# Scores of the first attention layer from fp16 halves, with the inverse row sums spread by GpSimd

### Which function is being tuned?

```python
q, k, v = heads(z @ Wq), heads(z @ Wk), heads(z @ Wv)     # z = layernorm(x); 8 heads of 32
scores = einsum('bhnd,bhmd->bhnm', q, k) / sqrt(32)
attn = softmax(where(adj, scores, -inf), axis=-1)
out = einsum('bhnm,bhmd->bhnd', attn, v)
x = x + relu(out) @ Wo
# then: gates of a routed layer (8 Sinkhorn rounds, top 32 tokens of each of 8 experts),
# a second graph attention, and a mixture of 8 experts
```

### Which lines change?

1. ScalarE writes q and k (times 64) as fp16 `q_hi` and `k_hi` instead of fp32 `qT` and `kT`. VectorE then makes `q_lo` and `k_lo` with two more `low_part` instructions of 128x512 and sets `qk_lo_kept`. `scores` sums three fp16 products a head, with the two heads taking turns: 12 matmuls a block.
2. VectorE takes the reciprocal of the 128x16 sums alone; a GpSimd copy spreads it to `rinv_wide`; turn_sums waits for this copy (`rinv_spread`).
3. On VectorE the probability copy `keep_probs(p, q, 2)` moves from the end of a frame to behind the first row maximum of the next, and `first_norm` moves from behind the fourth row maximum to the end of the frame.
4. At the end of the loop TensorE runs one half in the last but one frame, no longer behind the wait for `rinvT_kept`; two behind the output projection of the last frame, and one ahead of the last gates. ScalarE keeps the first two results (`keep_xl`) together in the last frame.

```diff
-        qT = pair("qT", [P, KD, N])
-        kT = pair("kT", [P, KD, N])
+        q_hi, q_lo, k_hi, k_lo = (pair(s, [P, KD, N], F16) for s in ("q_hi", "q_lo", "k_hi", "k_lo"))
...
+                if has(-1):
+                    p, q = near(i, g, -1)
+                    pool.wait_ge(rinv1_ready.sem, rinv1_ready.now(p, q + 1))
...
+                    nc.gpsimd.tensor_copy(rinv_wide[:, :, :].rearrange("p t (h d) -> p (t h) d", d=DK),
+                                          rinv[q][:, :].unsqueeze(2).broadcast_to([P, NT * NH, DK]))\
+                        .then_inc(rinv_spread.sem, 1)
...
-                    nc.scalar.activation(qT[h][:, :, :], big4(0)[:, 0:KD, :], ACT.Copy, scale=QSCALE / SPLIT ** 4)
-                    nc.scalar.copy(kT[h][:, :, :], big4(0)[:, KD:2 * KD, :]).then_inc(q_kept.sem, 1)
+                    nc.scalar.activation(q_hi[h][:, :, :], big4(0)[:, 0:KD, :], ACT.Copy, scale=QSCALE / SPLIT)
+                    nc.scalar.activation(k_hi[h][:, :, :], big4(0)[:, KD:2 * KD, :], ACT.Copy, scale=1 / SPLIT)\
+                        .then_inc(q_kept.sem, 1)
...
-                if has(-2) and not has(0):
-                    keep_xl(0 if has(-1) else 1)
+                if has(-2) and not has(-1):
+                    keep_xl(0)
+                    keep_xl(1)
...
                     for t in range(NT):
-                        for b in range(2):
...
-                                                   qT[g][at:at + DK, c, t * P:t * P + P], kT[g][at:at + DK, c, :],
-                                                   start=True, stop=True)
+                        for n, (qp, kp) in enumerate(((q_hi, k_hi), (q_hi, k_lo), (q_lo, k_hi))):
+                            for b in range(2):
...
+                                                       qp[g][at:at + DK, c, t * P:t * P + P], kp[g][at:at + DK, c, :],
+                                                       start=(n == 0), stop=(n == 2))
...
-                    pe.wait_ge(rinv1_ready.sem, rinv1_ready.now(p, q + 1))
+                    pe.wait_ge(rinv_spread.sem, rinv_spread.now(p, q + 1))
...
+                    if not has(-1):
+                        pe.wait_ge(rinvT_kept.sem, rinvT_kept.now(i - 1, g + 1))
+                        halves(1, 2)
...
-                        pe.wait_ge(rinvT_kept.sem, rinvT_kept.now(p, q + 1))
-                        halves(0, 2)
+                        halves(0, 1)
                 elif has(-2):
-                    halves(2, 2)
+                    halves(3, 1)
...
-                    pe.wait_ge(q_kept.sem, q_kept.now(j, h + 1))
+                    pe.wait_ge(qk_lo_kept.sem, qk_lo_kept.now(j, h + 1))
...
                     row_max1(0)
+                if has(-1):
+                    keep_probs(p, q, 2)
...
-                    nc.vector.reciprocal(rinv_wide[:, :, :].rearrange("p t (h d) -> p (t h) d", d=DK),
-                                         rowsum[q][:, :].unsqueeze(2).broadcast_to([P, NT * NH, DK]))                        .then_inc(rinv1_ready.sem, 1)
+                    nc.vector.reciprocal(rinv[q][:, :], rowsum[q][:, :]).then_inc(rinv1_ready.sem, 1)
+                if has(1):
+                    v.wait_ge(q_kept.sem, q_kept.now(j, h + 1))
+                    low_part(q_lo[h][:, :, :], big4(0)[:, 0:KD, :], q_hi[h][:, :, :], QSCALE / SPLIT)
+                    low_part(k_lo[h][:, :, :], big4(0)[:, KD:2 * KD, :], k_hi[h][:, :, :], 1 / SPLIT)\
+                        .then_inc(qk_lo_kept.sem, 1)
...
-                if has(2):
-                    first_norm()
...
-                if has(0):
-                    keep_probs(i, g, 2)
...
+                if has(2):
+                    first_norm()
```

More of the change, by code:

```diff
@@ L320, in bass_gnn_ffn_stack @@
         (mask_ready, z_ready, z_turned, zT_ready, zT_lo_ready, var_ready, rstd_ready, z2_ready, z2_turned, z2T_ready,
-         z2T_lo_ready, var2_ready, rstd2_ready, qk_made, q_kept, v_made, v_kept, o_made, rinv1_ready, rinv_turned,
+         z2T_lo_ready, var2_ready, rstd2_ready, qk_made, q_kept, qk_lo_kept, v_made, v_kept, o_made, rinv1_ready, rinv_spread, rinv_turned,
          rinvT_kept, oT_ready, y_made, x1_ready, gates_made, gates_kept) = (event(s, 2) for s in (
             "mask_ready", "z_ready", "z_turned", "zT_ready", "zT_lo_ready", "var_ready", "rstd_ready", "z2_ready",
-            "z2_turned", "z2T_ready", "z2T_lo_ready", "var2_ready", "rstd2_ready", "qk_made", "q_kept", "v_made",
-            "v_kept", "o_made", "rinv1_ready", "rinv_turned", "rinvT_kept", "oT_ready", "y_made", "x1_ready", "gates_made",
+            "z2_turned", "z2T_ready", "z2T_lo_ready", "var2_ready", "rstd2_ready", "qk_made", "q_kept", "qk_lo_kept", "v_made",
+            "v_kept", "o_made", "rinv1_ready", "rinv_spread", "rinv_turned", "rinvT_kept", "oT_ready", "y_made", "x1_ready", "gates_made",
             "gates_kept"))
@@ L567, in frame @@
                     inverse_root1(i - 1, g, var2_ready, rstd2_ready)
+                if has(-1):
+                    p, q = near(i, g, -1)
+                    pool.wait_ge(rinv1_ready.sem, rinv1_ready.now(p, q + 1))
+                    if has(-2):
+                        pool.wait_ge(rinv_turned.sem, rinv_turned.now(i - 1, g + 1))
+                    apart(pool)
+                    nc.gpsimd.tensor_copy(rinv_wide[:, :, :].rearrange("p t (h d) -> p (t h) d", d=DK),
+                                          rinv[q][:, :].unsqueeze(2).broadcast_to([P, NT * NH, DK]))\
+                        .then_inc(rinv_spread.sem, 1)
                 if has(2):
@@ L955, in scores @@
                     for t in range(NT):
-                        for b in range(2):
-                            c, at = (2 * u + b) // HC, (2 * u + b) % HC * DK
-                            ins = nc.tensor.matmul(big[at_big][:, b, t * N:t * N + N],
-                                                   qT[g][at:at + DK, c, t * P:t * P + P], kT[g][at:at + DK, c, :],
-                                                   start=True, stop=True)
+                        for n, (qp, kp) in enumerate(((q_hi, k_hi), (q_hi, k_lo), (q_lo, k_hi))):
+                            for b in range(2):
+                                c, at = (2 * u + b) // HC, (2 * u + b) % HC * DK
+                                ins = nc.tensor.matmul(big[at_big][:, b, t * N:t * N + N],
+                                                       qp[g][at:at + DK, c, t * P:t * P + P], kp[g][at:at + DK, c, :],
+                                                       start=(n == 0), stop=(n == 2))
                     ins.then_inc(scores_made.sem, 1)
@@ L1342, in row_max1 @@
                                                              big4(0 if u == 0 else 1)[:, k, :],
-                                                             mask_nm[g][:, k % 2, :], -1.0, -2 * MASKED,
+                                                             mask_nm[g][:, k % 2, :], -SPLIT ** -2, -2 * MASKED,
                                                              ALU.add, ALU.min, negmax[g][:, u, k:k + 1])
@@ L1357, in frame @@
                     row_max1(0)
+                if has(-1):
+                    keep_probs(p, q, 2)
+                if has(0):
                     row_max1(1)
```

### What did one profiled run look like?

The page is one execution under the profiler, slowest core; times in us unless marked ns, Lnnn a source line. Parts: engine busy times, 40 slices in busy tenths (PEclk is TensorE's granted clock), DMA queues, the critical chain, the costliest instruction groups (busy, mean ns, idle before and its releaser), DMA issues.

```text
span 1567.0 us, 33996 instructions
## 1 busy us (share of the span) xinstructions
PE 1462.4 (93%) x10342; PEld 1012.7 (65%) x10342; DVE 1255.8 (80%) x3985; ACT 1093.6 (70%) x3183; POOL 462.0 (29%) x318
## 2 busy tenths in 40 slices
PE   6899999999999997897679999999999999999997
PEld 4677777777777774443356666666666666666663
DVE  6899999999999985872038888888888888888886
ACT  4677778787777783432477777777777777777761
POOL 2111112111112110022434435435435335345320
PEclk9999999999999999999889999999999999999999
DMA  4122222222222213975612222222222222222200
GB/s 134 50 68 80 67 74 67 80 71 77 67 74 67 68 55 111 301 196 170 209 56 75 74 81 81 74 81 81 74 81 80 75 81 72 78 86 65 64 15 20
DMA packets 108302, 136.20 MB, mean 87 GB/s; under 512 B 16938, under 2 KB 78410, under 8 KB 107996
## 3 DMA queue, kind: packets, MB, share of 16 engines
q1 hardware_dynamic: 86172, 109.46, 22.2%
q10 hardware_dynamic: 21440, 24.52, 5.0%
q0 software_dynamic: 640, 1.60, 0.3%
HBM read 91.84 MB, written 43.71 MB: 86 GB/s over the span
## 4 chain that ended last, share of the span: by engine, by line
PE 36%; DVE 9%; issue 3%; ACT 1%; DMA 1%; POOL 1%; DVEq 0%; ACTq 0%; POOLq 0%
PE big L1123 16%; PE big L902 8%; PE work L902 7%; DVE x L1631 3%; PE turn L1139 2%; DVE acc L1605 1%; PE big L896 1%; DVE x L1627 1%; DVE z L1272 1%; DVE stats L1262 1%; PE big L1156 1%; PE big L1192 1%; DMA xl_dram<-xl,dest_u 1%; DVE mv L1266 0%; PE work L1212 0%
## 5 line engine op out<-in xcount | busy, mean ns | idle before, releaser
L1605 DVE SCALAR_TENSOR_TENSOR acc<-big,coef_low,acc 128x256 f32<-128x256 f32 x448 | 216.7, 484 | 47.8 <-PE big L1123 33.2
L721 ACT ACTIVATE probs<-masked,negmax 128x256 f32<-128x256 f32 x512 | 254.0, 507 | 0.0
L554 POOL TENSOR_TENSOR rstd<-var,minus_half 128x2 f32<-128x2 f32 x96 | 67.8, 707 | 554.5 <-DVE var L1268 554.5
L1341 DVE CUSTOM_DVE_ANT_0 masked<-big,mask_nm 128x256 f32<-128x256 f32 x512 | 183.6, 420 | 12.7 <-PE big L958 4.3
L666 POOL TENSOR_TENSOR wide_masked<-wide,mask_ds 128x1024 f32<-128x1024 f32 x64 | 184.7, 2910 | 21.2 <-POOL mask_ds L611 8.8
L1123 PE MATMUL big<-ew_hi,z_hi 128*128 128x512 f16 x512 | 153.0, 380 | 0.4 <-DVE acc L1605 0.3
L1123 PE MATMUL big<-ew_lo,z_hi 128*128 128x512 f16 x512 | 152.8, 380 | 0.0
L1123 PE MATMUL big<-ew_hi,z_lo 128*128 128x512 f16 x512 | 152.8, 380 | 0.0
L958 PE MATMUL big<-kT,qT 32*128 32x256 f32 x1024 | 144.8, 402 | 1.2 <-ACT v L758 1.0
L653 POOL TENSOR_TENSOR masked<-wide,mask_ds 128x512 f32<-128x512 f32 x32 | 40.6, 1270 | 343.1 <-ACT wide L862 343.1
L969 PE MATMUL turn<-ident,probs 128*128 128x128 f32 x1024 | 136.0, 276 | 0.6 <-ACT probsT L686 0.3
(11 more groups left out here) (260 smaller groups left out, 3193.7 us busy)
## 6 DMA issues: line engine op xcount, KB each, us to landing
xl_dram<-xl ACTq DMA_DIRECT2D x27, 520.0 KB, 5.1
xl<-xl_dram SPq DMA_DIRECT2D x27, 520.0 KB, 3.5
wide<-asrc_dram SPq DMA_DIRECT2D x27, 512.0 KB, 3.9
x_in<-in_x_dram SPq DMA_DIRECT2D x32, 256.0 KB, 2.7
adj_in<-in_adj_dram SPq DMA_DIRECT2D x32, 256.0 KB, 3.0
x_keep<-in_x_dram SPq DMA_DIRECT2D x32, 256.0 KB, 2.9
x_dram<-x SPq DMA_DIRECT2D x32, 256.0 KB, 2.1
zt_dram<-z2T SPq DMA_DIRECT2D x32, 256.0 KB, 2.0
```

The costliest lines, as they stand in the source:

```text
L721: ins = nc.scalar.activation(probs[u % 2][:, k, :], masked[u % 2][:, k, :], ACT.Exp, bias=negmax[g][:, u, k:k + 1], scale=-1.0, accum_out= ...
L1341: ins = nc.vector.tensor_tensor_reduce(masked[u % 2][:, k, :], big4(0 if u == 0 else 1)[:, k, :], mask_nm[g][:, k % 2, :], -1.0, -2 * MASK ...
L1605: ins = nc.vector.scalar_tensor_tensor(out=acc[cg][:, t, :], in0=bank[t][:, b * D:b * D + D], scalar=coef_low[cg][:, t, 2 * two + b:2 * tw ...
```

### How long did it take before?

| | |
|---|---|
| median of 3 runs | 1571.35 us (1569.27 to 1576.85) |
| the profiled execution | 1568.79 us, its span 1567.0 us |
| TensorE, VectorE, ScalarE, GpSimd busy | 93%, 80%, 70%, 29% of the span |
| granted TensorE clock, mean | 0.982 of full speed |

### Did it help?

Run time went down by 3.1%.

The changed kernel took 1522.14 us (median of 4 runs, 1520.88 to 1523.56) against 1570.44 for the kernel before, measured beside it: a ratio of 0.9685, 95% interval 0.9656 to 0.9713. The forecast was 1517 with a range of 1503 to 1553. The profiled execution took 1521.3 us with a span of 1519.1, before 1568.79 and 1567.0, so the spans differ by 47.9.

What follows compares the result with a forecast made beforehand. The prediction took TensorE's own work plus one wait, at turn_sums, to bound the full frames. Gains of 42 (full frames) + 2 (last score frames) + 8 (end) + 2 (start) = 54 us gave 1517 us, range 1503 to 1553.

Steps and rivals of the forecast that it cites:

- The scores: TensorE's score block falls from 1.07 to 0.80 us, fp16 matmuls running in pairs (1.41 if none overlaps); 1.08 saved a frame.
- The weight loads: Counter-case at the scores: by the skill's rule each pair waits for its load, 0.21 us, making the block 1.34.
- The wait at turn_sums: TensorE's 0.42 us a frame lost to the 3.35 us reciprocal goes away.
- The spread: GpSimd's copy of the reciprocal, taken as 1.3 us, between 0.68 for a cast and 1.94 for the mask.
- The 0.5 us of room at the low parts: VectorE's two low parts end by 303.13, about 0.5 us before TensorE reaches turn_sums at 303.68.
- the narrow place at the transposes of z: Normalised z for the gates is ready 0.12 us before TensorE wants it; no stall counted, up to 0.2 a frame kept.
- the moved VectorE pieces: The probability copy and first_norm in their new places on VectorE: none counted as late.
- The start: Start of the loop, in the first and second graphs: a gain of 2 us (-3 to 4).
- The last two frames with scores: Two more frames with scores before the last two frames, 2 x 1.08: 2 us (0 to 3).
- The tail: End of the loop on TensorE: 4.3 us up to the projection, 4.2 behind it; 8 us taken (5 to 9).
- The step that failed: Behind the last gates: VectorE's chain starts with the gates, so the tail's gain passes on whole, 0 us lost.
- rival B: A late VectorE or GpSimd makes TensorE wait anew at qk_lo_kept or rinv_spread; 1531 to 1553 us, chance 0.15.

Runs made afterwards that it cites:

- the heads on the same rows: Changed kernel with heads u and u + 4 sharing a block, so both use the same 32 rows: 1600.46 us, ratio 1.0193.
- the heads one after the other: Changed kernel with the score block's two loops exchanged, one head's three products before the other's: 1520.97 us, ratio 0.9669.
- part 2 alone: Kernel before the change, with only the 128x16 reciprocal and its spreading by GpSimd added, scores staying fp32: 1554.94 us, ratio 0.9903.
- the repeats: The changed kernel, unaltered, run again twice beside other runs: 1518.51 us (ratio 0.9663) and 1518.89 us (ratio 0.9665).
- part 4 undone: Changed kernel with the halves and keep_xl at the loop's end placed as before: 1521.52 us, ratio 0.9682.
- casts moved: Changed kernel with GpSimd's two index fills and casts ahead of the first loop: 1516.72, repeated 1516.96 us; with the old tail as well: 1525.65 us.
- the one with the wide reciprocal: Changed kernel with VectorE taking the 128x512 reciprocal again and no GpSimd copy: 1618.87 us, ratio 1.0291.
- the execution that had two: Changed kernel with an extra GpSimd all-reduce of a constant early in the loop, its result unread: 1519.19 us, ratio 0.9682.

### Why the prediction came out as it did

**The scores: right, a little small.** The block takes 0.76, forecast 0.80 (0.75 to 0.85): the 0.05 set aside for a first load that nothing hides was not needed. The pairs were read from fp32 rows; the block of the heads on the same rows took exactly the 1.41 that was its upper bound.

**The weight loads.** On the same rows products follow each other every 0.109 us with a new load of 93 ns for each. The Trainium skill (TensorE: Matmul & The Clock Gate, Part 3: Packing small matmuls — row/col tiling) says that a load overlaps a running matmul only on other row groups; by that the products would have needed 0.20, so this run does not bear the sentence out. With the heads one after the other, the second head's first product starts ahead of the first head's second. The same section of the Trainium skill says that matmuls start strictly in order; this run does not agree.

**The wait at turn_sums: right.** It is gone, and nothing took its place; part 2 alone gains 0.38 us a frame, forecast 0.42. The spread was mis-sized, 0.61 us against 1.3 taken (below even the bound of 0.68), and the small reciprocal is 0.25 against 0.20; both lie in slack. VectorE waits 0.38 us a frame at `q_lo` (0.6 forecast). The 0.5 us of room at the low parts is 314.31 - 313.72 = 0.6, and the narrow place at the transposes of z costs 0.03 at most: they take 0.55 to the next line, against 0.53 before. The frame of 16.46 against 16.5 is worth 2.3 us over 28 frames. The prediction counted nothing for the moved VectorE pieces. Without them the frame is 16.62, so they are worth 0.16 us that stand in no term of the sum, and the frame would have missed its 16.5 by 0.12.

**The start: not to be told from nothing.** 1.4 us against 2, but the second graph's reciprocal came at 64.89, 66.18 and 66.13 in three profiles of the changed kernel, so the gain is between 0.1 and 1.4. The last two frames with scores vary as well: 27.27 us here, 28.07 and 28.06 in the repeats.

**The tail: right up to the gates.** 8.7 us against 8, by the forecast's path: 4.3 up to the last projection and 4.4 behind it, forecast 4.3 and 4.2. With part 4 undone the stretch takes 19.2, so part 4 gives 6.0 of the 8.7; the rest comes with the other parts.

**The step that failed: "The chain on VectorE behind starts with the gates, so the shift is passed on."** It was argued for VectorE, not for what else the chain needs. GpSimd's all-reduce starts some 6 us after GpSimd's last cast, and the new tail brings the gates from 6.8 to 2.5 us behind that cast's start. The row was there to see: the earlier trace rows has the chain waiting on GpSimd right behind the gates, and GpSimd's idle time ahead of its all-reduce was named with `col` and looked like mere waiting. All profiled executions, by what they have in the tail:

| tail | profiles | wait for colmax | Sinkhorn ends after gates | gates to second loop |
|---|---|---|---|---|
| old (one with the casts moved) | 4 | 0.6 | 42.5 | 142.1 to 147.1, mean 144.1 |
| new | 8 | 2.8 to 3.0 | 44.7 to 47.2 | 145.6 to 152.9, mean 148.7 |
| new, casts moved | 2 | 1.1, 1.2 | 43.0, 43.1 | 143.5, 144.1 |

The wait, 2.2 to 2.4 us longer than before, is in every profiled execution of the new tail. The rest of Sinkhorn goes with the clock that TensorE was granted behind the idle time that this wait causes on it: Sinkhorn took 44.7 where the clock stayed at 1.00 (three profiles), 45.6 to 45.7 at about 0.76 (three), 47.2 at 0.55 and 0.53 (the first profile and the one with the wide reciprocal). The idle times were not the same: 2.57, 2.61 and 2.65 us where the clock stayed, 2.65, 2.69 and 2.73 at about 0.76, 2.73 and 2.78 at 0.53 and 0.55. In these eight the lower clock stands behind the longer idle time, with ties at 2.65 and 2.73. With the casts moved it was 0.88 and 0.95, and the clock stayed at 1.00. Of the 8.2 us, 4.7 are these two. The other 3.5 lie behind Sinkhorn, in transfers above all (VectorE's wait for the list of tokens 9.5 us, before 7.8); that stretch took 99.6 to 104.6 in the old tails and 100.1 to 108.1 in the new ones, so this is not shown to belong to the change. In the two repeats of the changed kernel the chain took 145.6 and 146.5, and less was given back. On the means of the table it is 4.7.

That the time fell into the range all the same does not bear the step out: the range was made wide for rival B's waits in the loop, and 8 us of a chain that was put at nothing fit into it.

**What stays open.** Whether moving the casts is faster in total. The chain is shorter by 5 us on the mean, but the stretch behind it was 801.5 and 802.3 us long, against 799.9, 800.7 and 802.0 in the changed kernel. The ratios are 0.9642 and 0.9645 against 0.9685, 0.9663 and 0.9665; the intervals overlap, and beside each other the two kernels were 1.5 us apart. Also open is whether the idle time alone decides on the clock behind it: no run changed that time and nothing else, and the eight lie close together. Nor does a run show why GpSimd stands still ahead of an all-reduce, only from when.

### What carries over to other kernels?

When work in front of a chain is shortened, ask of every engine in the chain when it is ready, not only of the one that starts it: an idle time named with the last releaser can hide one of almost the same length. Two parts of a change can need each other: the other three parts without the cheap reciprocal were 3% slower than no change, the reciprocal alone 1% faster, both 3% faster. And a short wait of TensorE is dear where the clock falls behind it, as it did with the wide reciprocal: 2.0 us of waiting were followed by 1.0 us more for the next product.

### What did the runs show of the hardware?

- GpSimd stood idle for 5.6 to 6.2 us between its other work and an all-reduce in all eleven cases where the input did not come later still, both times in the execution that had two, and once for 7.0 on the way back.
- Matmuls of two heads on different groups of 32 rows run side by side in both orders tried: block 0.758 with the heads in turn, 0.765 one after the other, 1.41 on the same rows.
- Behind idle times of TensorE of 2.57 to 2.78 us the granted clock of the 7 us behind them was 1.00 in three profiles, about 0.76 in three and about 0.54 in two, the lower ones behind the longer idle times.
- A copy on GpSimd that reads each of 16 numbers 32 times takes 0.61 us for 128x512, where the reciprocal that did the same on VectorE took 3.35.
